# Attention and shared expert of a transformer block: eight batches as a loop, or written out in a row

### What does this kernel compute?

```python
xn = _layernorm(x)
q = xn @ w_q.T                       # (8, 512, 512) -> 16 heads of 32
k, v = split(xn @ w_kv.T)            # one head of 32 each
q, k = apply_rotary(q * w, pos, xscale), apply_rotary(k * w, pos, 1 / xscale)
attn = softmax(where(causal, -max, einsum('bhid,bjd->bhij', q, k)))
attention = einsum('bhij,bjd->bihd', attn, v).reshape(8, 512, 512) @ w_proj.T + b_proj
shared = relu2(xn @ shared_up_w.T) @ shared_down_w.T
out = x + attention + shared + routed(xn)
```

### Which lines change?

On ScalarE, VectorE and TensorE the loop instruction over the batches becomes a Python loop, so that the program of each of these engines holds the eight batches one after the other, with `b` a plain number. The condition of one wait is adapted: it held for the batches inside the loop and not for the one ahead of it (b = -1), and still does. SyncE and GpSimd keep their loops.

```diff
@@ ScalarE @@
                 high(-1, name)
-            with act.Fori(0, B) as b:
+            for b in range(B):
                 def exps(h, i):
@@ VectorE @@
             place_values(-1)
-            with dve.Fori(0, B) as b:
+            for b in range(B):
                 def mask_and_min(h, i):
@@ TensorE @@
                 bank_free(b, name)
-                if name == "q0" and not isinstance(b, int):
+                if name == "q0" and b >= 0:
                     pe.wait_ge(xh_in, b * 32 + 32)
                     pe.wait_ge(xlo_in, b * 32 + 32)
@@ TensorE @@
             turn_values(-1)
-            with pe.Fori(0, B) as b:
+            for b in range(B):
                 def up(s):
```

### Where does the old version spend its time?

How to read it: one execution, slowest core, us unless ns; L and a number is a source line. 1 busy time by engine, 2 the same in 40 slices (tenths; PEclk the granted TensorE clock), 3 DMA queues, 4 the chain that set the end, 5 groups by cost and what they waited for, 6 DMA issues and landing times. The chain is left out here.

```text
span 2180.9 us, 43828 instructions
## 1 busy us (share of the span) xinstructions
PE 1831.4 (84%) x10080; PEld 1373.5 (63%) x10081; DVE 1154.6 (53%) x3293; ACT 894.0 (41%) x2473; POOL 825.6 (38%) x704
## 2 busy tenths in 40 slices
PE   5704888887888888888888888689999999999969
PEld 5603665656656656666566566467777777777744
DVE  7696755756637556566476565233333333333325
ACT  3312654645626635456266365123333333333311
POOL 0042332322413313223133132256666666666630
PEclk9957999999989999999999999999999999999989
DMA  8882423323324323323233232897777677777769
GB/s 297 309 265 57 127 86 97 98 81 92 108 85 117 101 77 109 93 89 109 91 93 114 70 122 72 231 254 116 117 115 116 117 116 116 117 115 117 116 162 357
DMA packets 191363, 285.79 MB, mean 131 GB/s; under 512 B 30582, under 2 KB 133118, under 8 KB 188002
## 3 DMA queue, kind: packets, MB, share of 16 engines
q0 software_dynamic: 60528, 96.90, 23.3%
q1 hardware_dynamic: 75602, 121.45, 18.1%
q10 hardware_dynamic: 55104, 66.19, 10.1%
HBM read 128.07 MB, written 134.14 MB: 120 GB/s over the span
## 5 line engine op out<-in xcount | busy, mean ns | idle before, releaser
L1234 POOL DMA_INDIRECT sums<-e_y,e_row x288 | 447.3, 1553 | 312.4 <-DVE e_y L1222 158.7
L720 POOL DMA_INDIRECT slot_rows<-m_row,m_idx x256 | 265.5, 1037 | 743.5 <-ACT m_sc L772 669.0
L772 ACT ACTIVATE m_sc<-m_sc,m_low 128x512 f32<-128x512 f32 (+3 forms) x512 | 283.1, 553 | 301.8 <-DVE m_low L893 298.3
L893 DVE CUSTOM_DVE_ANT_0 m_sc<-m_psS,cst 128x512 f32<-128x512 f32 (+3 forms) x512 | 240.4, 488 | 170.7 <-PE m_psS L1035 137.7
L1263 PE MATMUL e_psH<-e_w,e_xt 128*128 x1152 | 323.4, 403 | 0.2
L1263 PE MATMUL e_psY<-e_w,e_ht 128*128 x1152 | 300.1, 383 | 0.0
L1222 DVE TENSOR_SCALAR e_y<-e_psY,e_row 128x256 f32<-128x256 f32 x288 | 139.3, 484 | 240.5 <-DMA sums<-e_y,e_row 135.9
L1035 PE MATMUL m_psS<-m_ks,m_qs 96*128 96x256 f32 (+2 forms) x512 | 180.9, 395 | 86.4 <-DVE m_low L893 79.8
L1215 DVE TENSOR_SCALAR e_relu<-e_psH 128x256 f32<-128x256 f32 x288 | 122.2, 424 | 220.4 <-PE e_psH L1263 220.4
L1263 PEld LDWEIGHTS e_psH<-e_w,e_xt 128*128 128x128 f32 x1152 | 196.4, 190 | 41.2 <-issue 3.6
L1197 ACT ACTIVATE e_xt<-e_psX 128x256 f32<-128x256 f32 x288 | 110.7, 384 | 269.8 <-PE e_psX L1252 269.7
(11 more groups left out here) (178 smaller groups left out, 3065.6 us busy)
## 6 DMA issues: line engine op xcount, KB each, us to landing
e_row<-slot_rows ACTq DMA_DIRECT2D x288, 144.5 KB, 2.3
m_qs<-m_qhi SPq DMA_DIRECT2D x264, 64.0 KB, 2.0
e_w<-in_w SPq DMA_DIRECT2D x64, 256.0 KB, 4.0
m_qs<-m_qlo SPq DMA_DIRECT2D x132, 64.0 KB, 2.0
f_xt<-in_x SPq DMA_DIRECT2D x8, 1024.0 KB, 9.1
xnt_hi<-f_hi SPq DMA_DIRECT2D x8, 1024.0 KB, 4.2
xnt_lo<-f_lo SPq DMA_DIRECT2D x8, 1024.0 KB, 7.2
sums<-empty POOLq DMA_DIRECT2D x32, 256.0 KB, 3.0
```

Source lines behind the costliest of these rows:

```text
L720: pool.indirect_dma_start(out=xs, out_offset=bass.IndirectOffsetOnAxis(ap=idx[u][:, k:k + 1], axis=0), in_=row[u][:, :], in_offset=None).t ...
L772: nc.scalar.activation(cols, cols, ACT.Exp, bias=low[:, h % 2, i:i + 1], scale=-1.0, accum_out=total[:, h % 2, i:i + 1]).then_inc(exp_done, 1)
L893: nc.vector.tensor_tensor_reduce(out=sc[:, h % 2, SPC[i]:SPC[i] + n], in0=psS[k % 2][:, 0:n], in1=mask[:, S - n:S], scale=1.0, scalar=3.0e ...
L1234: pool.indirect_dma_start(out=sums[u % 2], out_offset=bass.IndirectOffsetOnAxis(ap=row[u % NR][:, ROW - 1:ROW].bitcast(U32), axis=0), in_= ...
```

### How fast was the old version?

| What | before |
|---|---|
| Time, median of three runs (us) | 2192.38 |
| The profiled execution's own time (us) | 2182.45 |
| Its span (us) | 2180.9 |
| TensorE busy (us, share) | 1831.4 (84%) |
| VectorE busy (us, share) | 1154.6 (53%) |
| ScalarE busy (us, share) | 894.0 (41%) |
| GpSimd busy (us, share) | 825.6 (38%) |
| Instructions in the profile | 43828 |

### What was predicted before the run?

The prediction took a ring of ScalarE, VectorE and TensorE to set each batch's pace, delayed at the loop's turn. Seven turns gave 23 us and computed waits 2 us: 2192.4 - 25 = 2167 us, range 2147 to 2183 us.

### Did it help?

Run time went down by 2.5%.

| What | before | after |
|---|---|---|
| Time, median (us) | 2190.86 (8 runs) | 2135.85 (8 runs) |
| Ratio | | 0.9752, 95% interval 0.9729 to 0.9774 |
| Profiled execution: time, span (us) | 2182.45, 2180.9 | 2134.82, 2133.3 |
| TensorE busy (us) | 1831.4 | 1816.2 |
| Instructions in the profile | 43828 | 40649 |

The kernel became faster by 55 us, where 25 us were forecast (2167 us, range 2147 to 2183).

A forecast was written before the change was run, and what follows sets the result against it.

The forecast's parts named there:

- VectorE's 2.73 us of issue time at the turn: Between batches, VectorE's next instruction waits 2.73 us though its scores are ready; written out, it starts 2.73 us earlier.
- ScalarE is later still: At the batch turn, first row minimum at about 641.2 us, ScalarE's exponential only at 642.81, its relu at 645.01.
- no stop of TensorE's own: At the batch turn TensorE only waits for VectorE's minima and ScalarE's relu, without a stop of its own.
- Seven turns at 3.3 us are 23 us.: At the loop's seven batch turns, relu and query projection come some 3.3 us earlier each, saving 23 us.
- The second term: Inside the batches, waits that compute a value from the batch number become constants, saving 2 us in all.
- The way to the other side: Added code arrives late: two 2.73 us stops in eight batches cost 44 us, ending at 2211 us; chance of slower 0.06.

### Why was the prediction right in its way and wrong in its size?

**The main cause: the turns of VectorE and ScalarE, which run side by side.** At the end of a batch both engines branch back, and each then handles nothing for a while: VectorE for 2.73 us, ScalarE, whose branch follows the issue of its store, for 4.2 us. A packet of instructions is loaded in each of these gaps. The next batch needs both, for the row minima and for the exponentials and the relu that frees TensorE's bank. With VectorE alone written out the kernel took 2188.4 us, with ScalarE alone 2186.9 us, against about 2190 us; with both, and TensorE's loop kept, 2134.7 us, which is the whole gain (2135.9 us with all three). With four batches in each loop body, so that six of seven turns go and every value is still computed, the kernel took 2156.0 us against 2189.4: 5.6 us a turn, or 39 us for seven. In the traces before and after, one turn, from VectorE's last addition to the minima of head 1, went from 13.07 to 6.90 us, which makes 43 us for seven; counted from head 15's minima, and as the mean of all seven, it went from 51.04 to 44.45 us, 46 us together.

**The stop was found, and where it lies.** The prediction read VectorE's 2.73 us of issue time at the turn, and that ScalarE is later still, as what the change removes, and saw no stop of TensorE's own there. All three hold: after the change VectorE's next operation, the one that makes the row minimum, follows the last addition with no gap, ScalarE's exponential starts 0.7 us after that operation does, and TensorE's loop put back alone left the time where it was.

**The step that failed: "Seven turns at 3.3 us are 23 us."** The prediction let the relu, and the query projection behind it, come 3.3 us earlier at each turn: VectorE's 2.73 us and the 0.6 us by which the up-projection had ended ahead of the relu. The term was mis-sized; it is 6.2 us by the timelines of one turn and 5.6 us by the run with six turns less. Two things were missing in it. First, the relu was held to 3.3 us because the up-projection was taken at the speed that the timeline showed; that speed was the low clock of 1.2 GHz, which followed TensorE's 3.8 us of idling in all seven turns. After the change that idling is 0.98 us, the granted clock stays at 1.0, the up-projection no longer binds, and the query projection starts 4.26 us earlier. Second, the sum ended there. The projection behind it also ran at the low clock, 4.55 us to the next scores, and now takes 2.88 us; with 0.24 us more up to the minima this makes 6.17 us. The clue stood in the trace before: matmuls of 512 columns at 0.63 us in the first slot and 0.39 us elsewhere.

**The clock is part of the turn's price, not a gain of its own.** With matmuls put into TensorE's idle time and the loops kept, the first slot was 1.6 us shorter in the three of seven batches whose clock stayed high than in the other four, but the kernel took 2191.9 us, no less than before: the low clock then lay more in the end of the batch, which became 1.0 us longer. With a stop of 3.0 us put back into the written-out kernel the low clock returned too, and the price was 3.5 us a batch. The change itself moved low clock as well: none was left in the first slots, more lay in the batches' ends (37 us in place of 24), and over the eight batches it fell from 117 to 80 us. How much of the 55 us is the clock's stays open; the projection's 1.67 us at each turn is its size in one place.

**The second term: 2 us for waits whose value is computed.** Inside the batches more was gained than that, but not where the term put it. From head 1's to head 15's first minimum, where no turn lies, a batch took 96.3 us before, 96.6 us with ScalarE alone written out and 95.9 us with the filling matmuls, but 95.3 us with VectorE alone written out, 95.0 us with VectorE and ScalarE, and 95.3 us after: about 1.0 us in each of eight batches, which with the turns' 46 us makes the 54 us by which these eight batches are shorter in the traces. A part of it shows as VectorE's issue time ahead of the rotation's shuffle, which fell from 9.3 us to 0.6 us. Computing the values is not the reason for that: with four batches in each loop body the same number of values is computed, yet those stops stand in the first batch of a body only (2.3 us), and the other six batches take 95.3 us as well. What it is in a loop's first batch that makes them stays open, and so does whether the 8 us count in full, for with VectorE alone written out, where they are gone too, the kernel took only 1 us less, at most 6.6 us by the interval.

The price of the computed values themselves was not measured alone. In the stretch from head 0's minima to head 1's, with no turn ahead and the clock at 1.0, a batch with them is 0.4 us longer than one without (7.38 us in the four-batch bodies, 6.99 after). Over the other slots, again with the clock at 1.0, it is 0.3 us longer (94.0 us in those six batches, 93.7 us with VectorE and ScalarE written out; 95.0 us before). As an estimate this makes some 5 us in all, in place of 2. TensorE's cost nothing that can be measured.

**The way to the other side did not occur.** Late instruction code was feared at 2.73 us twice a batch. The copies are straight-line code, and no stop of that kind stands in the trace after: VectorE's waits at the first minimum put down to issue fell from 19.4 us to 0.4 us, while the two instruction queues together moved 0.92 + 0.48 = 1.40 MB in place of 0.38 + 0.87 = 1.25 MB.

### What carries over to other kernels?

A stop that several engines make at the same time is removed only when all that the next work needs are freed: taking it from one of two engines gained nothing (0.9991 and 0.9987), from both 0.9738, so one-sided trials would have rejected a 2.5% gain. A gain left over by one cause is not yet the other's: waits with computed values looked like the price of some 8 us, until a run that kept the values and took only the turns away showed most of it gone too. When a gap is priced from a timeline, follow the chain past it to the next shared point, and look at the granted clock behind it: durations read there may themselves be an effect of the gap. A loop can stay on an engine that has long work queued ahead of its branch, as TensorE has here with some 7 us of matmuls: they covered the one stop of 4.97 us that its seven turns had.

### What did the runs show of the hardware that was not expected?

- The stop behind a loop's branch differs by engine: 2.73 us on VectorE, 4.2 us on ScalarE (from its branch at 638.41 us to its next record at 642.64). On TensorE the next register instruction starts 0.3 us after the start of its branch in six of seven turns, and 4.97 us after it in the one at 1070.59 us, where instructions were loaded. In the run with one real turn among the four-batch bodies VectorE's was 3.13 us.
- Filling TensorE's idle time does not remove low clock for good. With 14 extra matmuls in 3.8 us of idling the first slots of seven batches had 14 us at 1.2 GHz in place of 55 us, but the ends of the batches 41 us in place of 24 us, and the time did not move. The Trainium skill, "TensorE: Matmul & The Clock Gate", section "Part 1: The HAM clock gate (the "warmup" mystery)", names 1.2 and 2.4 GHz as the two states and ties them to how busy TensorE was; both levels are seen here, the low one behind TensorE's 3.8 us of idling, and the move of the low stretch is the runs' own finding.
